# Two products with an adjacency matrix in ten column panels: another order of e's chunks, column halves in the first product, the last panel in three steps

## The chip, the cores and the metric

The kernel runs on one core of a Trainium2 chip. The metric is the device time of one execution in microseconds (us). The median of three runs of the kernel before is 416.85 us (416.01 to 418.59). The trace is of one profiled execution of it.

## The reference

With x of 5120 x 64 and adj of 5120 x 5120, all in float32 (LN is a layer norm over the 64 columns):

```python
h0 = maximum(LN(x), 0)
u  = par_u[0] * par_u[1] * (diag_u[:, None] * h0[:2048] @ W_u) + h0[:2048]
i  = par_i[0] * par_i[1] * (diag_i[:, None] * h0[2048:] @ W_i) + h0[2048:]
e  = concatenate([u, i])
h  = adj @ (adj.T @ e)
out = x + LN(h) * ln_gamma + ln_beta + h0
```

Nearly all of the work is in the two products with adj.

## The kernel before

The 5120 rows are 40 tiles of 128 rows; two neighbouring tiles are a pair, 20 pairs in all. adj is walked in ten panels p of 512 columns. A panel (10.5 MB) is loaded from HBM once, by ten transfers of four tiles (1 MB) on SyncE's queue, into one of two buffers of `work`, and serves both products.

**First product.** `add_pairs` (line 463) accumulates v = e.T @ panel in a bank of PSUM, `v_sum`. The stationary operand is a tile of e (128 x 64) and the moving one a tile of the panel (128 x 512). The even tile of a pair writes PSUM partitions 0 to 63, the odd one 64 to 127, in the two halves of the array's columns. When the 20 pairs are added, ACT copies the 128 x 512 sums to `v_t`, and `flip_v` (line 470) multiplies them with `fold` (two identities on top of each other), which adds the two halves and turns v to have the panel's columns on the partitions (`v_flip`). ACT then copies `v_flip` in four shifted forms into `v_rep`, eleven copies (lines 299 to 305).

**Second product.** VectorE transposes each pair of the panel in place in blocks of 32 x 32 (`turn`, line 355) once `add_pairs` has read it. `wide_step` (line 487) multiplies 32 of the 40 tiles with `v_rep`, 128 matmuls of 32 rows, 64 columns and 512 moving columns, eight side by side in the array. `narrow_step` (line 502) does the other 8 tiles with 64 matmuls of 256 moving columns. VectorE adds each step's sums into `h_acc` (`take_h`, lines 365 and 368). A load of panel p + 2 into a buffer waits for the steps of panel p (line 182).

**Order.** Every engine's queue is written out by hand. On TensorE a panel p runs: two pairs of p, `flip_v(p-1)`, two pairs, `wide_step(p-1)`, five pairs, `narrow_step(p-1)`, eleven pairs. On VectorE: four turns of p, the wide take of p-1, five turns, the narrow take of p-1, eleven turns. After the last panel, `wide_step` and `narrow_step` of panel 9 stand alone.

**Front.** e is made in five chunks of 8 tiles. For a chunk, VectorE takes the row sums and centers (`center_rows`), ACT squares, VectorE sums (`var`), ACT takes the root, VectorE inverts; meanwhile TensorE turns the centered rows (`flip_rows`, line 438), ACT clips and copies them, TensorE multiplies with W (`multiply`, line 451), VectorE scales the product (`take_product`), and GpSimd adds (`add_h`). All four flips use two banks, and each multiply waits until VectorE has taken the product before it.

**Finish.** For each of four groups of 8 tiles TensorE subtracts the row means by a matmul with `center` (line 536), ACT squares, VectorE sums, ACT takes the root, VectorE inverts and scales, GpSimd multiplies with gamma and adds the residual, SyncE stores. The narrow tiles are a fifth group, whose means are subtracted with `center_fold` (line 542); VectorE does its gamma and, after the GpSimd groups, its residual (lines 424 and 427).

Of the kernel before, what the change touches and what calls it, by code (L numbers as in the profile page):

```python
# [6 lines left out]
ALU = mybir.AluOpType  # L7
# [3 lines left out]
P = 128  # L11
# [10 lines left out]
def build(nc, x, adj, W_u, diag_u, par_u, W_i, diag_i, par_i, ln_gamma, ln_beta, out):  # L22
# [16 lines left out]
    FLIP_AT = 2  # L39
    WIDE_AT = 4  # L40
    NARROW_AT = 9

    with ExitStack() as ctx:  # L43
# [16 lines left out]
        v_t = sb("v_t", [P, W])  # L60
        ident = sb("ident", [P, P])
        fold = sb("fold", [P, D])
        center = sb("center", [P, P])
        center_fold = sb("center_fold", [P, D])
        w_both = sb("w_both", [P, 2, D])
# [4 lines left out]
        stat = sb("stat", [P, 5, T])  # L70
# [4 lines left out]
        total, mean, ssq, std, rstd = (stat[:, k, :] for k in range(5))  # L75
# [10 lines left out]
        fin_bank = [v_sum[0], v_sum[1], v_flip, spare, h_sum[0]]  # L86

        x_in = [sem(f"x_in{c}") for c in range(CHUNKS)]
        w_in = sem("w_in")
        diag_in = sem("diag_in")  # L90
# [4 lines left out]
        consts = sem("consts")  # L95
# [68 lines left out]
        def _(sp):  # L164
# [10 lines left out]
            sp.dma_start(diag[:, 0:TU], diag_u.rearrange("(p t) -> p t", t=TU)).then_inc(diag_in, 16)  # L175
            sp.dma_start(diag[:, TU:T], diag_i.rearrange("(p t) -> p t", t=TI)).then_inc(diag_in, 16)
            for c in range(2, CHUNKS):
                load_x(c)
            for p in range(PANELS):
                for k in range(GROUPS):  # L180
# [11 lines left out]
            sp.wait_ge(y_ready, TAIL + 1)  # L192
# [4 lines left out]
        def _(pool):  # L197
            nc.gpsimd.memset(eps[:], EPS).then_inc(eps_ready, 1)
            nc.gpsimd.memset(ident[:], 0.0)
            nc.gpsimd.memset(fold[:], 0.0)  # L200
            nc.gpsimd.memset(center_fold[:], -1.0 / D).then_inc(pool_step, 1)
            pool.wait_ge(pool_step, 1)
            nc.gpsimd.affine_select(out=ident[:], in_=ident[:], compare_op=ALU.not_equal, fill=1.0, base=0,
                                    pattern=[[-1, P]], channel_multiplier=1)
            for tile, fill in ((fold, 1.0), (center_fold, 1.0 - 1.0 / D)):
                nc.gpsimd.affine_select(out=tile[:], in_=tile[:], compare_op=ALU.not_equal, fill=fill, base=0,
                                        pattern=[[-1, D]], channel_multiplier=1)
            nc.gpsimd.memset(center[:], 0.0).then_inc(pool_step, 1)
            pool.wait_ge(pool_step, 2)
            nc.gpsimd.memset(center[0:D, 0:D], -1.0 / D).then_inc(pool_step, 1)  # L210
            pool.wait_ge(pool_step, 3)
            nc.gpsimd.memset(center[D:P, D:P], -1.0 / D).then_inc(pool_step, 1)
# [353 lines left out]
```

## Time and profile before

| what | us |
|---|---|
| the profiled execution | 416.06 |
| its span, first to last instruction | 414.3 |
| TensorE busy | 384.1 |
| VectorE busy | 291.3 |
| ScalarE busy | 60.7 |
| GpSimd busy | 38.0 |

Busy time says how full an engine is, not who holds up the end. For that the profile follows the chain of work that ended last, back from the last instruction. In its rows a number is the start in us, the next the duration in us, then the engine, what was written and the line. A matmul in float32 is two instructions in the trace, so a count of x256 stands for 128 matmuls. PEld is TensorE's loading of stationary operands, which runs beside its matmuls.

### The profile page before, as it was taken

The page shows a single profiled execution, that of the slowest core. Times are in us where ns is not written, and L with a number is a line of the kernel's source. Part 1 is how long each engine was busy: PE and PEld are TensorE (multiplying, and loading weights), DVE is VectorE, ACT ScalarE, POOL GpSimd, SP SyncE. Part 2 cuts the span into 40 slices and gives each one's busy share as a digit, 9 for nine tenths or more (in the row PEclk, how much of TensorE's full clock was granted, in tenths as well). Part 3 has the DMA queues.
Part 4 walks back from the last instruction along what each step waited for, and adds up shares of the span by engine and source line. Part 5 has one row for each costly group of instructions (what it writes and reads, how often), then busy time and mean ns, then how long its engine had stood idle before and what let it go on. Part 6 is the DMA issues. An engine that isn't in the chain of part 4 may idle for free.

```text
span 414.3 us, 10511 instructions
## 1 busy us (share of the span) xinstructions
PE 384.1 (93%) x4868; PEld 165.9 (40%) x4868; DVE 291.3 (70%) x339; ACT 60.7 (15%) x152; POOL 38.0 (9%) x47
## 2 busy tenths in 40 slices
PE   3895999999999999999999999999999999998770
PEld 2342344343434434343443434344343434434370
DVE  4739985990994699199469919946991994694254
ACT  4220120040012004001200400120040022004021
POOL 4332940000000000000000000000000000000036
PEclk9997999999999999999999999999999999999995
DMA  7999995992997599299759929975992997000003
GB/s 211 387 387 387 386 387 200 387 387 75 368 385 264 174 387 386 75 369 387 261 180 385 387 70 371 386 258 179 387 386 70 372 388 256 2 2 2 2 11 117
DMA packets 55820, 108.31 MB, mean 261 GB/s; under 512 B 2752, under 2 KB 3776, under 8 KB 55776
## 3 DMA queue, kind: packets, MB, share of 16 engines
q1 hardware_dynamic: 55104, 107.51, 71.3%
q8 instruction: 38, 0.62, 0.6%
q10 hardware_dynamic: 608, 0.07, 0.1%
q0 software_dynamic: 64, 0.07, 0.1%
q14 instruction: 6, 0.05, 0.0%
HBM read 106.32 MB, written 1.31 MB: 260 GB/s over the span
## 4 chain that ended last, share of the span: by engine, by line
PE 88%; DVE 3%; POOL 3%; issue 2%; DMA 1%; ACT 1%; ACTq 1%; POOLq 0%; DVEq 0%
PE v_sum L463 42%; PE h_sum L487 34%; PE h_sum L502 9%; PE v_flip L470 3%; POOL work L252 1%; DMA w_both<-L_gnn_W_i_dram 1%; DVE work L355 1%; PE h_sum L451 1%; POOL xr L254 1%; DVE h_acc L368 0%; DVE e L346 0%; POOLq L43 0%; POOL e L231 0%; PE h_sum L438 0%; ACTq L261 0%
## 5 line engine op out<-in xcount | busy, mean ns | idle before, releaser
L355 DVE STREAM_TRANSPOSE work<-work 128x1024 f32<-128x1024 f32 x200 | 227.6, 1205 | 0.8 <-POOL xr L238 0.8
L463 PE MATMUL v_sum<-work,e 128*64 128x512 f32 x800 | 182.7, 606 | 0.1
L487 PE MATMUL h_sum<-work,v_rep 32*64 32x512 f32 x2560 | 139.9, 589 | 0.6 <-ACT v_rep L299 0.6
L368 DVE TENSOR_TENSOR h_acc<-h_sum,h_acc 128x512 f32<-128x512 f32 (+1 forms) x72 | 35.1, 550 | 94.3 <-PE h_sum L487 90.4
L463 PEld LDWEIGHTS v_sum<-work,e 128*64 128x64 f32 x800 | 55.1, 139 | 109.3 <-issue 108.1
L487 PEld LDWEIGHTS h_sum<-work,v_rep 32*64 32x64 f32 x2560 | 56.9, 132 | 82.1 <-issue 81.3
L294 ACT COPY v_t<-v_sum 128x512 f32<-128x512 f32 x10 | 5.9, 585 | 279.8 <-PE v_sum L463 279.8
L502 PE MATMUL h_sum<-work,v_rep 32*64 32x256 f32 x1280 | 37.1, 377 | 2.6 <-DVE h_acc L368 2.6
L252 POOL TENSOR_TENSOR work<-work,gamma 128x512 f32<-128x512 f32 x4 | 5.5, 1375 | 343.9 <-DVE work L420 343.9
L502 PEld LDWEIGHTS h_sum<-work,v_rep 32*64 32x64 f32 x1280 | 28.7, 131 | 14.7 <-issue 7.3
L305 ACT COPY v_rep<-v_flip 32x256 f32<-32x256 f32 x80 | 29.0, 363 | 1.2
L451 PE MATMUL h_sum<-w_both,v_rep 64*128 64x64 f32 x80 | 8.1, 365 | 7.3 <-DVE e L346 6.9
L470 PEld LDWEIGHTS v_flip<-fold,v_t 128*128 128x128 f32 x80 | 9.7, 191 | 8.9 <-issue 7.3
L470 PE MATMUL v_flip<-fold,v_t 128*128 128x64 f32 x80 | 11.1, 281 | 0.7 <-ACT v_t L294 0.7
L451 PEld LDWEIGHTS h_sum<-w_both,v_rep 64*128 64x128 f32 x80 | 7.4, 270 | 10.4 <-issue 9.6
L438 PE MATMUL h_sum<-ident,h_acc 128*128 128x128 f32 x20 | 4.2, 348 | 6.3 <-DVE h_acc L328 6.3
L231 POOL TENSOR_TENSOR e<-e,h_acc 128x512 f32<-128x512 f32 x5 | 6.4, 1272 | 20.0 <-DVE e L346 20.0
L365 DVE COPY h_acc<-h_sum 128x512 f32<-128x512 f32 (+1 forms) x8 | 3.9, 550 | 5.4 <-PE h_sum L487 5.4
L337 DVE RECIPROCAL stat<-stat 128x8 f32<-128x8 f32 x5 | 1.0, 201 | 9.4 <-ACT stat L273 9.3
L438 PEld LDWEIGHTS h_sum<-ident,h_acc 128*128 128x128 f32 x20 | 2.8, 176 | 10.0 <-issue 8.9
L299 ACT COPY v_rep<-v_flip 128x256 f32<-128x256 f32 x10 | 3.7, 372 | 20.6 <-PE v_flip L470 20.6
L238 POOL TENSOR_TENSOR xr<-xr,beta 128x512 f32<-128x512 f32 x5 | 6.4, 1275 | 0.4
(58 smaller groups left out, 83.9 us busy)
## 6 DMA issues: line engine op xcount, KB each, us to landing
work<-adj_dram SPq DMA_DIRECT2D x100, 1024.0 KB, 14.3
xr<-x_dram SPq DMA_DIRECT2D x5, 256.0 KB, 5.2
out_dram<-xr SPq DMA_DIRECT2D x8, 128.0 KB, 1.8
out_dram<-xr SPq DMA_DIRECT2D x1, 256.0 KB, 2.1
w_both<-L_gnn_W_u_dram ACTq DMA_DIRECT2D x2, 16.0 KB, 5.1
w_both<-L_gnn_W_i_dram ACTq DMA_DIRECT2D x2, 16.0 KB, 5.2
gamma<-L_gnn_ln_gamma_dram POOLq DMA_DIRECT2D x1, 32.0 KB, 5.2
beta<-L_gnn_ln_beta_dram POOLq DMA_DIRECT2D x1, 32.0 KB, 5.3
```

The costliest lines, as they stand in the source:

```text
L231: nc.gpsimd.tensor_tensor(e[:, chunk(c), :], e[:, chunk(c), :], hv[:, chunk(c), :], ALU.add).then_inc(e_ready, 1)
L238: nc.gpsimd.tensor_tensor(xr[:, chunk(c), :], xr[:, chunk(c), :], over_tiles(beta[:], CHUNK), ALU.add).then_inc(xr_ready, 1)
L252: nc.gpsimd.tensor_tensor(z, z, over_tiles(gamma[:], 8), ALU.mult).then_inc(fin_gamma, 1)
L305: last = nc.scalar.copy(v_rep[SQ * g:SQ * g + SQ, s], blocks[SQ * q:SQ * q + SQ])
L355: nc.vector.transpose(pair, pair).then_inc(pair_turned, 1)
L368: nc.vector.tensor_tensor(rows, sums, rows, ALU.add).then_inc(h_taken, 1)
L438: last = nc.tensor.transpose(h_sum[c % 2][:, P * k:P * k + P], hv[:, first:first + 2, :].rearrange("p t d -> p (t d)"), ident[:])
L451: last = nc.tensor.matmul(h_sum[2 + odd][:, D * k:D * k + D], turned[d, c % 2, k, :], w_both[d, kind, :], start=True, stop=True)
L463: last = nc.tensor.matmul(v_sum[p % 2][D * h:D * h + D, :], e[:, 2 * u + h, :], work[:, p % 2, 2 * u + h, :], start=u == 0, stop=u == PAIR ...
L470: last = nc.tensor.matmul(v_flip[:, D * j:D * j + D], v_t[:, P * j:P * j + P], fold[:], start=True, stop=True)
L487: last = nc.tensor.matmul(h_sum[g][D * h:D * h + D, 0:WIDE * SQ].rearrange("d (t r) -> d t r", r=SQ), v_rep[SQ * g:SQ * g + SQ, s, jb, :], ...
L502: last = nc.tensor.matmul(h_sum[g][D * h:D * h + D, 0:NARROW * SQ].rearrange("d (t r) -> d t r", r=SQ), v_rep[SQ * g:SQ * g + SQ, s, jb, : ...
```

## The change

- **First product.** Each tile of the panel is now split into two halves of 256 columns. Both halves use the same tile of e; the first writes PSUM partitions 0 to 63, the second 64 to 127. A pair is four matmuls of 256 columns instead of two of 512. v needs no fold: `v_t` is 128 x 256, and `flip_v` is two transposes.
- **Order of a panel.** `wide_step(p-1)` still follows four pairs of p; `narrow_step(p-1)` now follows all 20 pairs of p, and `flip_v(p)` follows it. VectorE's narrow take stands behind 16 turns.
- **Front.** x chunks and the first loads of adj alternate on SyncE's queue; the loads of diag go to ACT's queue and those of par to GpSimd's. Centering is one operation less per chunk, the multiply uses a block-diagonal W (`w_two`) with four matmuls instead of eight, and each flip has a bank of its own. The first three chunks are flipped and multiplied ahead of the first pairs; the other two between pairs.
- **Last panel.** Its second product runs in three steps: the first 8 tiles of each half of the wide tiles, the second 8, and the narrow ones, with the takes and the finish of earlier groups between them. For the narrow group gamma is folded into a second set of matmuls with `center_fold`, and its residual waits for no other group.

The core of the diff:

```diff
-            for p in range(1, PANELS):
-                add_pairs(p, 0, FLIP_AT)
-                flip_v(p - 1)
-                add_pairs(p, FLIP_AT, WIDE_AT)
+            flip_v(0)
+            for p in range(1, PANELS):
+                add_pairs(p, 0, WIDE_AT)
                 wide_step(p - 1)
-                add_pairs(p, WIDE_AT, NARROW_AT)
+                add_pairs(p, WIDE_AT, PAIRS)
                 narrow_step(p - 1)
-                add_pairs(p, NARROW_AT, PAIRS)
-            flip_v(PANELS - 1)
-            wide_step(PANELS - 1)
-            narrow_step(PANELS - 1)
+                flip_v(p)
...
-                    for h in range(2):
-                        last = nc.tensor.matmul(v_sum[p % 2][D * h:D * h + D, :], e[:, 2 * u + h, :],
-                                                work[:, p % 2, 2 * u + h, :], start=u == 0, stop=u == PAIRS - 1)
+                    for t in range(2 * u, 2 * u + 2):
+                        for h in range(2):
+                            last = nc.tensor.matmul(v_sum[p % 2][D * h:D * h + D, 0:W // 2], e[:, t, :],
+                                                    work[:, p % 2, t, W // 2 * h:W // 2 * h + W // 2],
+                                                    start=t == 0, stop=t == T - 1)
...
-                for j in range(JB):
-                    last = nc.tensor.matmul(v_flip[:, D * j:D * j + D], v_t[:, P * j:P * j + P], fold[:],
-                                            start=True, stop=True)
+                for k in range(JB // 2):
+                    last = nc.tensor.transpose(v_flip[:, P * k:P * k + P], v_t[:, P * k:P * k + P], ident[:])
...
             load_x(0)
             load_x(1)
-            for c in range(2, CHUNKS):
-                load_x(c)
+            for k in range(CHUNKS - 2):
+                load(0, k)
+                load_x(k + 2)
...
+            pe.wait_ge(h_taken, G * LAST_STEP)
+            pe.wait_ge(pair_turned, PAIRS * PANELS)
+            pe.wait_ge(gamma_ready, 1)
+            add_part(h_sum, 0, range(4))
+            add_part(late, 1, range(1))
+            pe.wait_ge(h_taken, G * (LAST_STEP + 1))
+            center_group(0)
+            center_group(1)
+            add_part(late, 1, range(1, 4))
+            pe.wait_ge(fin_scaled, 2)
+            add_narrow(range(2))
+            pe.wait_ge(h_taken, G * (LAST_STEP + 2))
+            center_group(2)
+            center_group(3)
+            add_narrow(range(2, 4))
+            pe.wait_ge(h_taken, G * (LAST_STEP + 3))
```

The new functions of the last panel, `add_part` (its matmuls have 256 columns; `add_narrow` is alike) and VectorE's `take_part`:

```python
def add_part(banks, part, rounds):
    for n in rounds:
        if part == 0:
            pe.wait_ge(v_ready, G * last_p + n + 1)
        for jb in range(JB):
            for g in range(G):
                for h in range(2):
                    last = nc.tensor.matmul(
                        banks[g][D * h:D * h + D, 0:WIDE // 2 * SQ].rearrange("d (t r) -> d t r", r=SQ),
                        v_rep[SQ * g:SQ * g + SQ, SHIFTS[n], jb, :],
                        rows_of(last_p, WIDE * h + WIDE // 2 * part, WIDE // 2, g,
                                G * jb + (g - SHIFTS[n]) % G),
                        start=n == 0 and jb == 0, stop=n == G - 1 and jb == JB - 1)
        if n == G - 1:
            last.then_inc(step_done, 1)

def take_part(banks, part, first, count):
    dve.wait_ge(step_done, LAST_STEP + part + 1)
    for g in range(G):
        rows = h_acc[:, first:first + count, g, :]
        sums = banks[g][:, 0:count * SQ].rearrange("p (t r) -> p t r", r=SQ)
        nc.vector.tensor_tensor(rows, sums, rows, ALU.add).then_inc(h_taken, 1)
```

Three places in the queues. The first is TensorE at the start: L438 (now L477) flips a chunk's rows, L451 (now L488) multiplies a chunk with W, L463 (now L500) adds tiles of panel 0 to v. Before:

```order
L438 MATMUL h_sum<-ident,h_acc 128x128 x8
L451 MATMUL h_sum<-w_both,v_rep 128x64 x16
L463 MATMUL v_sum<-work,e 64x512 x4
L438 MATMUL h_sum<-ident,h_acc 128x128 x4
L463 MATMUL v_sum<-work,e 64x512 x4
L451 MATMUL h_sum<-w_both,v_rep 128x64 x8
L463 MATMUL v_sum<-work,e 64x512 x4
```

And now:

```order
L477 MATMUL h_sum<-ident,h_acc 128x128 x8
L488 MATMUL h_sum<-w_two,v_rep 128x128 x8
L477 MATMUL v_sum<-ident,h_acc 128x128 x4
L488 MATMUL h_sum<-w_two,v_rep 128x128 x4
L500 MATMUL v_sum<-work,e 64x256 x8
L477 MATMUL v_flip<-ident,h_acc 128x128 x4
L500 MATMUL v_sum<-work,e 64x256 x8
L488 MATMUL h_sum<-w_two,v_rep 128x128 x4
```

Chunk 2's flip and multiply now stand ahead of the first pairs, and the multiply for chunk 3 behind the fourth pair.

The second place is TensorE within the panel loop, from the first pairs of a panel on: L487 (now L524) is the wide step, L502 (now L539) the narrow step, L470 (now L508) the turn of v. Before:

```order
L463 MATMUL v_sum<-work,e 64x512 x4
L487 MATMUL h_sum<-work,v_rep 64x512 x128
L463 MATMUL v_sum<-work,e 64x512 x10
L502 MATMUL h_sum<-work,v_rep 64x256 x64
L463 MATMUL v_sum<-work,e 64x512 x26
L470 MATMUL v_flip<-fold,v_t 128x64 x4
```

And now:

```order
L500 MATMUL v_sum<-work,e 64x256 x16
L524 MATMUL h_sum<-work,v_rep 64x512 x128
L500 MATMUL v_sum<-work,e 64x256 x64
L539 MATMUL h_sum<-work,v_rep 64x256 x64
L508 MATMUL v_flip<-ident,v_t 128x128 x2
```

The narrow step and the turn of v moved behind the panel's last pair, and the turn became two matmuls.

The third place is VectorE from the last takes of the loop on: L355 (now L376) turns pairs, L368 (now L389) takes a step's sums (16x32 the wide step's, 8x32 the narrow step's), L434 takes the first part of the last panel. Before:

```order
L355 STREAM_TRANSPOSE work<-work 128x1024 x5
L368 TENSOR_TENSOR h_acc<-h_sum,h_acc 128x8x32 x4
L355 STREAM_TRANSPOSE work<-work 128x1024 x11
L368 TENSOR_TENSOR h_acc<-h_sum,h_acc 128x16x32 x4
L368 TENSOR_TENSOR h_acc<-h_sum,h_acc 128x8x32 x4
```

And now:

```order
L376 STREAM_TRANSPOSE work<-work 128x1024 x12
L389 TENSOR_TENSOR h_acc<-h_sum,h_acc 128x8x32 x4
L376 STREAM_TRANSPOSE work<-work 128x1024 x4
L434 TENSOR_TENSOR h_acc<-h_sum,h_acc 128x8x32 x4
L438 TENSOR_REDUCE fin<-work 128x8 x2
```

The narrow take of panel 8 now stands behind twelve of the turns that follow the wide take, and four turns of panel 9 stand behind it.

## Rows read from the trace of the kernel before

**Rows 1.** The page: the chain's shares by engine, and transfers in 40 slices.
```profile
PE 88%; DVE 3%; POOL 3%; issue 2%; DMA 1%; ACT 1%; ACTq 1%; POOLq 0%; DVEq 0%
...
GB/s 211 387 387 387 386 387 200 387 387 75 368 385 264 174 387 386 75 369 387 261 180 385 387 70 371 386 258 179 387 386 70 372 388 256 2 2 2 2 11 117
```
**Rows 2.** The chain in order of time (start, duration, what), the front.
```profile
14.86 3.61 PE v_sum L463 x8
18.47 0.66 PE h_sum L438 x4
...
31.51 4.62 DVE work L355 x4
...
36.91 1.97 PE h_sum L451 x16
38.89 10.52 PE v_sum L463 x40
```
**Rows 3.** The same chain, one panel, and the last wide step within the loop.
```profile
49.41 1.03 PE v_flip L470 x8
...
52.31 13.92 PE h_sum L487 x256
66.23 4.44 PE v_sum L463 x20
70.67 3.64 PE h_sum L502 x128
74.31 11.31 PE v_sum L463 x52
...
342.01 13.92 PE h_sum L487 x256
```
**Rows 4.** Timeline of the finish (start, duration, engine, line; in brackets the idle time before).
```profile
396.22 2.05 PE L536 MATMUL v_sum<-center,h_acc 128*128 128x128 f32 x16
...
397.41 0.60 ACT L314 ACTIVATE work<-v_sum 128x512 f32<-128x512 f32 x1 [17.82 <-PE v_sum L536]
...
398.04 0.69 DVE L416 TENSOR_REDUCE fin<-work 128x8 f32<-128x512 f32 x1 [0.23 <-ACT work L314]
...
398.76 0.30 ACT L316 ACTIVATE fin<-fin,eps 128x8 f32<-128x8 f32 x1 [0.75 <-DVE fin L416]
...
399.10 0.20 DVE L418 RECIPROCAL fin<-fin 128x8 f32<-128x8 f32 x1 [0.37 <-ACT fin L316]
399.33 0.69 DVE L420 TENSOR_TENSOR work<-v_sum,fin 128x512 f32<-128x512 f32 x1
...
399.89 1.90 PE L542 MATMUL h_sum<-center_fold,h_acc 128*128 128x64 f32 x16
...
410.94 0.69 DVE L427 TENSOR_TENSOR xr<-xr,work 128x512 f32<-128x512 f32 x1 [2.56 <-POOL xr L254]
```
**Rows 5.** Timeline of TensorE's weight loads within a panel, one of the pairs'.
```profile
214.07 0.14 PEld L463 LDWEIGHTS v_sum<-work,e 128*64 128x64 f32 x2 [0.28 <-issue]
```
**Rows 6.** Timeline of VectorE within a panel.
```profile
174.98 2.48 DVE L368 TENSOR_TENSOR h_acc<-h_sum,h_acc 128x512 f32<-128x512 f32 x4 [9.79 <-PE h_sum L487]
...
183.06 1.42 DVE L368 TENSOR_TENSOR h_acc<-h_sum,h_acc 128x256 f32<-128x256 f32 x4
184.39 17.01 DVE L355 STREAM_TRANSPOSE work<-work 128x1024 f32<-128x1024 f32 x15
```
**Rows 7.** Timeline of the start, VectorE's first wait for the small loads.
```profile
8.87 0.49 DVE L376 TENSOR_SCALAR diag<-diag,par 128x16 f32<-128x16 f32 x2 [0.89 <-DMA w_both<-L_gnn_W_i_dram]
```
**Rows 8.** TensorE by stretches: length, busy (instructions), granted clock, transfers' share, GB/s.
```profile
36.00:37.00 1.00, 0.09 (x2) 0.50 1.04 385
...
42.50:43.00 0.50, 0.50 (x4) 1.00 1.05 385
```
**Rows 9.** The same view at the end of the last wide step.
```profile
390.00:392.50 2.50, 0.00 (x0) 1.00 0.00 0
```
**Rows 10.** Groups of instructions by line and form: count, busy us, mean ns, idle before.
```profile
L463 PEld LDWEIGHTS v_sum<-work,e 128*64 128x64 f32 x800 | 55.1, 139 | 109.3 <-issue 108.1 <-POOL e L231 0.3
```

More of the change, by code:

```diff
@@ L73, in build @@
         eps = sb("eps", [P, 1])
[L75 removed]
+        total, ssq, std, rstd = (stat[:, k, :] for k in range(4))
         hv = h_acc[:].rearrange("p t g r -> p (t g r)")[:, 0:T * D].rearrange("p (t d) -> p t d", d=D)
@@ L202, in _ @@
+            pool.dma_start(par[:, 1, :], row_of(par_i).to_broadcast([P, 2])).then_inc(par_in, 16)
             pool.wait_ge(pool_step, 1)
             nc.gpsimd.affine_select(out=ident[:], in_=ident[:], compare_op=ALU.not_equal, fill=1.0, base=0,
[L204 to L207, printed above, removed]
@@ L211, in _ @@
             pool.wait_ge(pool_step, 3)
-            nc.gpsimd.memset(center[D:P, D:P], -1.0 / D).then_inc(pool_step, 1)
-            pool.wait_ge(pool_step, 4)
-            for tile, fill in ((fold, 1.0), (center_fold, 1.0 - 1.0 / D)):
-                nc.gpsimd.affine_select(out=tile[:], in_=tile[:], compare_op=ALU.not_equal, fill=fill, base=-D,
-                                        pattern=[[-1, D]], channel_multiplier=1)
+            nc.gpsimd.affine_select(out=center_fold[:, 0, :], in_=center_fold[:, 0, :], compare_op=ALU.not_equal,
+                                    fill=1.0 - 1.0 / D, base=-D, pattern=[[-1, D]], channel_multiplier=1)
@@ L304, in repeat_v @@
                         g = (q + s) % G
-                        last = nc.scalar.copy(v_rep[SQ * g:SQ * g + SQ, s], blocks[SQ * q:SQ * q + SQ])
+                        last = nc.scalar.copy(moved(slice(SQ * g, SQ * g + SQ), s), blocks[SQ * q:SQ * q + SQ])
                     last.then_inc(v_ready, 1)
@@ L443, in multiply @@
                 if c == 0:
-                    pe.wait_ge(w_in, 6 * 16)
+                    pe.wait_ge(w_in, 4 * 16)
                 kind = 0 if CHUNK * c < TU else 1
                 pe.wait_ge(turned_ready, c + 1)
-                at_least(pe, product_taken, 2 * c)
+                at_least(pe, product_taken, c - 1)
                 for k in range(4):
-                    for odd in range(2):
-                        d = slice(D * odd, D * odd + D)
-                        last = nc.tensor.matmul(h_sum[2 + odd][:, D * k:D * k + D], turned[d, c % 2, k, :],
-                                                w_both[d, kind, :], start=True, stop=True)
-                        if k == 3:
-                            last.then_inc(e_product, 1)
+                    last = nc.tensor.matmul(h_sum[2 + c % 2][:, P * k:P * k + P], turned[:, c % 2, k, :],
+                                            w_two[:, kind, :], start=True, stop=True)
+                last.then_inc(e_product, 1)
             def add_pairs(p, first, end):
@@ new lines, in add_narrow @@
+            def add_narrow(rounds):
+                for n in rounds:
+                    for k in range(JB // 2):
+                        for g in range(G):
+                            for h in range(2):
+                                jb = JB // 2 * h + k
+                                last = nc.tensor.matmul(
+                                    h_sum[g][D * h:D * h + D, 0:NARROW * SQ].rearrange("d (t r) -> d t r", r=SQ),
+                                    v_rep[SQ * g:SQ * g + SQ, SHIFTS[n], jb, :],
+                                    rows_of(last_p, 2 * WIDE, NARROW, g, G * jb + (g - SHIFTS[n]) % G),
+                                    start=n == 0 and k == 0, stop=n == G - 1 and k == JB // 2 - 1)
+                    if n == G - 1:
+                        last.then_inc(step_done, 1)
```

210 lines of the change are left out of this document (128 added, 82 removed).

## The prediction, made before the changed kernel ran

> **What bounds the kernel now.** I read the page's chain first: TensorE (PE) carries 88% of it [rows 1], so only PE's time and what PE waits for counts. The chain in order of time then splits the span of 414.3 us into three stretches. The front, from 0 to 52.31, ends where the first wide step starts; here PE waits for e's chunks and for VectorE (DVE): it stands still under four turns of DVE, 4.62 us, and then runs slowly, ten pairs in 10.52 us [rows 2]. The middle repeats: from the wide step at 52.31 to that at 342.01 there are eight panels of 36.21 us, and inside one no row but PE's [rows 3]. The end, 72.3 us to 414.3, holds the wide and narrow steps of panels 8 and 9 and a finish in which DVE, ScalarE (ACT) and GpSimd (POOL) hand work to each other [rows 4]. I cost each stretch apart.
>
> **Middle: column halves.** A pair of tiles was two matmuls of 512 columns, one in each half of the array's columns, each run as two passes. Weight loads come two in 0.14 us, with 0.28 between [rows 5]: about 0.43 is the period of one pass on both halves, and a pair has two. Now a pair is four matmuls of 256 columns, so four periods with half the columns and the same two loads in each. The columns streamed stay the same; the number of loads and matmuls doubles. The nearest row is the narrow step, which streams 256 columns too: 16 periods in 3.64 us [rows 3], 0.2275 each. Every change from one kind of matmul to another has an edge in it: five pairs take 4.44 and thirteen 11.31 [rows 3], so 16 periods more cost 6.87, 0.429 each, and of the 4.44 ten periods are 4.29 and the edge 0.15. Less that edge, narrow has 0.217 a period. So a panel's 80 periods cost 17.36 instead of 40 x 0.429 = 17.16: 0.2 us more. Bounds: 0 (half of 0.429) and 0.2275 - 0.2145 = 0.013 x 80 = 1.0 us a panel. I take 0.2, as the edge is visible in the pairs too.
> The Trainium skill, "TensorE: Matmul & The Clock Gate", Part 1 on the 56 ns gap, gives each matmul a fixed 2.5 ns beyond its columns when the clock is full. By it, the halves would cost 0.1 us a panel and the sum would be 1 us lower.
>
> **Middle: the turn of v and the order.** The fold of v (four matmuls in two passes) took 1.03 us with its edges [rows 3]. Two transposes replace it; four of this kind (L438) took 0.66 at full clock [rows 2], so two take about 0.4: 0.6 less. The loop had six changes of kind per panel and now has five, one edge of 0.15 less. Sum per panel: +0.2 - 0.6 - 0.15, rounded -0.6, so 35.6 us; over eight panels **-4.8 us** (bounds +3 and -6).
> What is costed at nothing: (a) The narrow step now comes after all pairs, so the two last 1 MB loads of a panel are issued eleven pairs, some 10 us, later. SP waits there, and only the next panel's loads are queued behind it, which wait for a later step anyway. They are needed after flip, four pairs, wide step and twelve pairs, 0.4 + 3.6 + 13.9 + 10.4 = 28 us on; two loads of 1.05 MB at 387 GB/s take 5.4 [rows 1]. (b) ACT's copies of v now start four pairs, 3.6 us, ahead of the wide step, where they had two; v's own copy to SBUF hides under the narrow step. (c) On DVE, 12 turns lie between the two takes of h: counted from a wide step's end 2.5 for the take and 12 x 1.135 (15 in 17.01 [rows 6]) make 16.1; PE reaches the narrow step's end at 14.1 + 3.6 = 17.7, so DVE waits 1.6, takes for 1.4, and turns four more by 23.8. The next wide step, at 21.7, needs only the first 16 pairs turned, at 16.1, and the narrow take, at 19.2. If that cover went, each us late would be a us of PE.
>
> **Front.** Bytes first. The page's transfer row has 211 GB/s in its first slice of 10.36 us, 2.19 MB, then 387 [rows 1]. The third x chunk now lies behind two chunks of 0.26 MB and one load of 1.05: 1.83 MB, so at 9.4; the fourth at 12.8, the fifth at 16.2. DVE: center chunk 2 (reduce and one fused operation, 0.70 each by the reduce and multiply of the finish [rows 4]) 9.4 to 10.8, gain 0.5, inverse 0.4, product 0.7 to 12.4. The fused form with two tensor inputs is not in the trace; it lies between the plain 0.70 and 0.87 with the small operation it replaces. PE: the first products wait for W, which landed at 8.87 [rows 7] and now is issued a few tenths later, so 9.2; two at half clock (16 instructions took 1.97 [rows 2]) to 13.2; flip 2 to 14.3; ACT's copy 0.6; product 2 to about 16.3. PE's order puts this product ahead of the first pairs, so pairs start at 16.3, later than the 14.86 of before [rows 2]. From there nothing waits for e: four pairs 3.6, flip 0.6, product 1.1, twice, is 26.9. DVE takes product 4 by 27.7 and then has 13 turns of 1.135 to reach pair 16, at 42.5. PE alone: three chunks more, 10.7, then v's copy and turn 1.0, four pairs 3.6: 42.8. Transfers alone: panel 0 and x, 11.8 MB, land at 35.2, the second group of panel 1 at 40.6, plus two pairs 42.4. Three limits within half a us. The first two pairs of before, at 14.86, took 3.61, twice their four periods of 0.43 [rows 2, 3]; if product 2 and the first pairs still run at half, about 1 us comes on top: wide step 0 at 43.5 instead of 52.31, **-8.8 us**. Bounds: 42.4 by transfers, and 52.3 if the chain of e gives nothing.
>
> **End.** From wide step 8: 13.9 + 16 pairs 14.0 + narrow 3.6 = 31.6. Then a new wait. The last panel's first step wants all 200 pairs turned, and DVE's queue holds the narrow take of panel 8 ahead of the last four turns: 1.42 + 4 x 1.135, with the handovers 6.1 us, after the narrow step. PE has only 0.4 us of flip to fill it, so it stands 5.7 us. That is longer than the stand that ended at 36.91, under 4.62 us of turns [rows 2], behind which the granted clock was 0.50, the half level of 1.2 GHz, and was back at full at 42.5 [rows 8]; 2.5 us without PE at 390 left it at 1.00 [rows 9]. So I expect the first part (16 periods, 3.5 us) at half for the most part: that restart cost 2.8 us (1.97 for the half of it, and 10.52 for 20 periods, 8.6), of which I take 2.7: 6.2. From its end I follow the queues with the finish's durations [rows 4]: takes 1.4; two centerings 1.1 each, to 3.6; ACT square, DVE reduce, root, reciprocal, multiply for two groups to 6.9; PE's second part is done at 6.4 and its first narrow half waits for 6.9; second take to 8.4; groups 2 and 3 centered to 10.5, narrow's rest to 11.6; DVE scale and narrow take to 14.2; two rows of eight folds 1.9 each to 18.1; last scale and add, which no longer wait for POOL as the row at 410.94 did, to 19.85. That row ended at 411.63, 2.67 before the span's end; so 22.5. End: 31.6 + 6.1 + 6.2 + 22.5 = 66.4 against 72.3, **-5.9 us** (bounds: -9 without the clock's fall; 0 if the three steps overlap nothing, as the part at half and the wait alone cost 8.4).
>
> **Sum.** -8.8 - 4.8 - 5.9 = -19.5: span 394.8. The profiled execution took 416.06, 1.76 more than its span, so 396.5. The median of the runs, 416.85, is 0.2% above that execution, so the ratio is 0.95.
>
> **Rivals.**
> *Front gives less* (0.14). PE's order and ACT's order tie the first pairs to chunk 2, whose x now lies behind a 1 MB load; every us of it passes to DVE's turns and to PE. For it: three engines wait for each other in one chain, and the three limits are close. Against: by my times chunk 1 of e is ready at 17.2 and wanted at 21.6, and DVE stands some 2.7 us before product 4. If half or all of the gain is lost: 401 to 405.
> *Halves cost the whole row* (0.10). Without subtracting the edge, +0.8 us a panel more, 404.5. Against: the pairs' own edge.
> *No long stand at the end* (0.05): clock stays full, 394, or the wait too is mostly gone, 391.
> *Loads not hidden: slower* (0.04). If the two loads of 0.14 us came after a period's matmuls instead of under them, the 80 periods of each of ten panels would give 112 us, 508. It decides from 20 / 800 = 25 ns a period on. For it: all 800 load instructions of before, 55.1 us busy [rows 10], use all 128 rows, and they double. Against: the pairs' period of 0.43 is no longer than that of the wide step, 13.92 / 32 = 0.435 [rows 3], whose loads lie in four row groups; exposed loads would show there as 0.14 more.
> The skill's same page, Part 3, says that weight loads overlap running matmuls only where the row group differs, which by itself would speak for this rival, or where the load goes to a background buffer; the trace's equal periods agree with the second.
>
> **How the numbers follow.** Forecast 0.67, with its own bounds 391 to 402; the rest as above. The range that leaves out no more than 2 in 10 holds the forecast, the better end and most of the less-gain cases: 391 to 405. One per cent is about what a measurement of this kernel can tell from no change; only the slow rival lies above it, and 0.02 for a front and halves that both miss: faster 0.94, same 0.02, slower 0.04.
>
> **What would show it.** Wide step 0 at 43.5 in the chain; a panel of 35.6 with loads every 0.217 in L500; no PE wait in the middle; PE waiting about 5.7 us for DVE's turns ahead of L581 and a granted clock of 0.50 behind it; 22.5 us from the first part's end. A panel above 36.2, or a wide step 0 after 48, would make the prediction wrong.

## The result and the profile after

The changed kernel takes 405.76 us (median of four runs, 405.56 to 407.83). The kernel before, timed beside it, takes 417.72 (416.01 to 418.69). The ratio is 0.973, with a 95% interval of 0.969 to 0.977: 2.7% faster, where 396.5 us, a ratio of 0.95, had been forecast, and 0.8 us above the range. The profiled execution is the longest of the four, 407.83 with a span of 406.0; the others have spans near 403.9.

The chain of the page after, which answers to [rows 1]: PE still carries nearly all of it, and VectorE has twice its share.

```profile
PE 89%; DVE 6%; DMA 2%; ACTq 1%; issue 0%; ACT 0%; POOL 0%; DVEq 0%; POOLq 0%
PE v_sum L500 40%; PE h_sum L524 31%; PE h_sum L539 8%; DVE work L376 5%; PE h_sum L581 2%; DMA w_two<-L_gnn_W_i_dram 2%; PE h_sum L488 2%; PE v_sum L581 2%; PE v_flip L508 1%; ACTq L274 1%; PE spare L633 1%; PE v_flip L628 0%; PE v_sum L606 0%; PE h_sum L606 0%; PE h_sum L596 0%
```

I cut the span where the prediction cut it. The chain in order of time (start, duration, what) gives the front, which answers to [rows 2]:

```profile
3.46 2.76 ACTq L274
...
6.26 8.49 DMA w_two<-L_gnn_W_i_dram
...
14.79 3.78 PE h_sum L488 x16
...
20.11 2.07 PE h_sum L488 x8
22.19 2.99 PE v_sum L500 x16
...
34.27 0.69 DVE e L369
34.97 11.71 DVE work L376 x11
...
47.31 2.34 DVE work L376 x2
```

The load of W (ACT's queue, L274, the first of two) stands for 2.76 us at its issue and lands 8.49 us after that. The first products start at 14.79, the first pairs at 22.19, and DVE's turns of panel 0 end ahead of the first wide step at 49.69. The same view, a panel and the last wide step within the loop, answers to [rows 3]:

```profile
49.69 13.99 PE h_sum L524 x256
63.68 13.96 PE v_sum L500 x128
77.65 3.64 PE h_sum L539 x128
81.29 0.37 PE v_flip L508 x2
81.66 3.60 PE v_sum L500 x32
85.26 13.92 PE h_sum L524 x256
...
333.73 13.92 PE h_sum L524 x256
```

From 85.26 to 333.73 lie seven panels of 35.50 us, and nothing but PE is in them. And the end:

```profile
361.61 3.72 PE h_sum L539 x128
...
365.36 1.42 DVE h_acc L389 x4
366.78 4.54 DVE work L376 x4
...
371.41 9.39 PE h_sum L581 x256
380.80 0.20 PE v_sum L581 x4
...
389.87 1.80 PE h_sum L596 x64
```

| stretch | before | predicted | after | measured less predicted |
|---|---|---|---|---|
| front, to wide step 0 | 52.31 | 43.5 | 49.69 | +6.2 |
| eight panels | 289.70 | 284.9 | 284.04 | -0.9 |
| end, from wide step 8 | 72.3 | 66.4 | 72.27 | +5.9 |
| span | 414.3 | 394.8 | 406.0 | +11.2 |

So the middle gave its gain, the front 2.6 us of 8.8, and the end nothing of 5.9. These are the stretches of the longest execution; the median missed the forecast by 9.3 us, not 11.2.

### The profile page after: what moved, and what is told of

Same layout as the page of the kernel before. It is cut to its first block, busy times and chain, and to the rows that moved or that the text cites. A ratio compares the mean times of both kernels' runs of the same rounds, so it can differ in the third digit from the quotient of the medians.

```text
span 406.0 us, 12439 instructions
## 1 busy us (share of the span) xinstructions
PE 380.2 (94%) x5840; PEld 226.1 (56%) x5840; DVE 288.6 (71%) x332; ACT 58.8 (14%) x152; POOL 38.9 (10%) x48
## 4 chain that ended last, share of the span: by engine, by line
PE 89%; DVE 6%; DMA 2%; ACTq 1%; issue 0%; ACT 0%; POOL 0%; DVEq 0%; POOLq 0%
PE v_sum L500 40%; PE h_sum L524 31%; PE h_sum L539 8%; DVE work L376 5%; PE h_sum L581 2%; DMA w_two<-L_gnn_W_i_dram 2%; PE h_sum L488 2%; PE v_sum L581 2%; PE v_flip L508 1%; ACTq L274 1%; PE spare L633 1%; PE v_flip L628 0%; PE v_sum L606 0%; PE h_sum L606 0%; PE h_sum L596 0%
## 5 line engine op out<-in xcount | busy, mean ns | idle before, releaser
L376 DVE STREAM_TRANSPOSE work<-work 128x1024 f32<-128x1024 f32 x200 | 227.6, 1207 | 0.0
L500 PE MATMUL v_sum<-work,e 128*64 128x256 f32 x1600 | 178.9, 383 | 0.0
L500 PEld LDWEIGHTS v_sum<-work,e 128*64 128x64 f32 x1600 | 113.6, 138 | 64.5 <-issue 10.3
L524 PE MATMUL h_sum<-work,v_rep 32*64 32x512 f32 x2304 | 125.9, 589 | 0.5 <-DVE work L376 0.5
L524 PEld LDWEIGHTS h_sum<-work,v_rep 32*64 32x64 f32 x2304 | 50.5, 132 | 71.5 <-issue 70.6
L389 DVE TENSOR_TENSOR h_acc<-h_sum,h_acc 128x512 f32<-128x512 f32 (+1 forms) x64 | 31.2, 551 | 72.1 <-PE h_sum L524 59.5
L308 ACT COPY v_t<-v_sum 128x256 f32<-128x256 f32 x10 | 3.7, 372 | 258.7 <-PE v_sum L500 258.7
L539 PE MATMUL h_sum<-work,v_rep 32*64 32x256 f32 x1152 | 33.4, 378 | 0.0
L539 PEld LDWEIGHTS h_sum<-work,v_rep 32*64 32x64 f32 x1152 | 25.7, 131 | 7.0 <-issue 3.5
L488 PE MATMUL h_sum<-w_two,v_rep 128*128 128x128 f32 x40 | 8.2, 376 | 7.9 <-DMA w_two<-L_gnn_W_i_dram 7.2
L581 PE MATMUL h_sum<-work,v_rep 32*64 32x256 f32 x256 | 9.4, 460 | 5.8 <-DVE work L376 5.8
L488 PEld LDWEIGHTS h_sum<-w_two,v_rep 128*128 128x128 f32 x40 | 7.2, 274 | 9.5 <-DMA w_two<-L_gnn_W_i_dram 7.6
L434 DVE TENSOR_TENSOR h_acc<-h_sum,h_acc 128x256 f32<-128x256 f32 x8 | 2.8, 415 | 9.7 <-PE h_sum L581 9.7
L438 DVE TENSOR_REDUCE fin<-work 128x8 f32<-128x512 f32 x5 | 3.4, 686 | 6.2 <-ACT work L331 6.2
L581 PE MATMUL v_sum<-work,v_rep 32*64 32x256 f32 x128 | 7.3, 376 | 0.0
L581 PE MATMUL spare<-work,v_rep 32*64 32x256 f32 x64 | 7.3, 376 | 0.0
## 6 DMA issues: line engine op xcount, KB each, us to landing
xr<-x_dram SPq DMA_DIRECT2D x5, 256.0 KB, 11.9
```

The costliest lines, as they stand in the source:

```text
L376: nc.vector.transpose(pair, pair).then_inc(pair_turned, 1)
L389: nc.vector.tensor_tensor(rows, sums, rows, ALU.add).then_inc(h_taken, 1)
L488: last = nc.tensor.matmul(h_sum[2 + c % 2][:, P * k:P * k + P], turned[:, c % 2, k, :], w_two[:, kind, :], start=True, stop=True)
L500: last = nc.tensor.matmul(v_sum[p % 2][D * h:D * h + D, 0:W // 2], e[:, t, :], work[:, p % 2, t, W // 2 * h:W // 2 * h + W // 2], start=t ...
L524: last = nc.tensor.matmul(h_sum[g][D * h:D * h + D, 0:WIDE * SQ].rearrange("d (t r) -> d t r", r=SQ), v_rep[SQ * g:SQ * g + SQ, s, jb, :], ...
L539: last = nc.tensor.matmul(h_sum[g][D * h:D * h + D, 0:NARROW * SQ].rearrange("d (t r) -> d t r", r=SQ), v_rep[SQ * g:SQ * g + SQ, s, jb, : ...
```

## The experiments

Each run is compared with the kernel before, timed beside it, whose medians lay between 416 and 419 us. Wide step 0 started between 46 and 50 us in executions with the same order of loads: at 49.69 in the changed kernel's profile, at 48.14, 48.18 and 48.05 in the runs below that change only its last panel (waits by part, stand filled, two steps), at 46.51 in the one that undoes the halves. So the runs are read by their stretches, and time differences under 2 us only with their intervals.

**Halves and turn of v undone.** `add_pairs`, `v_t`, `fold` and the eleven copies as before; all else as changed.

```diff
-                    for t in range(2 * u, 2 * u + 2):
-                        for h in range(2):
-                            last = nc.tensor.matmul(v_sum[p % 2][D * h:D * h + D, 0:W // 2], e[:, t, :],
-                                                    work[:, p % 2, t, W // 2 * h:W // 2 * h + W // 2],
-                                                    start=t == 0, stop=t == T - 1)
+                    for h in range(2):
+                        last = nc.tensor.matmul(v_sum[p % 2][D * h:D * h + D, :], e[:, 2 * u + h, :],
+                                                work[:, p % 2, 2 * u + h, :], start=u == 0, stop=u == PAIRS - 1)
...
-                for k in range(JB // 2):
-                    last = nc.tensor.transpose(v_flip[:, P * k:P * k + P], v_t[:, P * k:P * k + P], ident[:])
+                for j in range(JB):
+                    last = nc.tensor.matmul(v_flip[:, D * j:D * j + D], v_t[:, P * j:P * j + P], fold[:],
+                                            start=True, stop=True)
...
```

> The changed kernel with the first product as before: a pair is two matmuls of 512 columns in the two halves of the array, v is copied with 512 columns and turned by four matmuls with fold; order, front and last panel stay. Theory: a period of 256 columns costs only 2 to 3 ns more than half of one of 512, and the fold costs 0.6 us more than two transposes, so a panel takes 36.1 instead of 35.50 and the whole 5 to 6 us more, about 411. Rival (the halves' doubled loads cost something that the order hides): a panel stays at or below 35.5, 405 or less.

Measured: 409.07 us (408.7 to 410.0), ratio 0.983 (0.981 to 0.984). A panel in its chain:

```profile
46.51 13.92 PE h_sum L535 x256
60.43 13.88 PE v_sum L509 x64
74.31 3.64 PE h_sum L550 x128
77.95 1.03 PE v_flip L518 x8
78.99 3.58 PE v_sum L509 x16
82.57 13.92 PE h_sum L535 x256
```

A panel is 36.06. Against before's 36.21 the order alone gives 0.15, the one edge. Against after, the turn is 1.03 to 0.37, 0.66 less, and the 20 pairs 17.46 to 17.56, 0.10 more. All three parts of the middle are told apart here. The time lies 2 us under the 411 expected, as this execution's wide step 0 came at 46.51, though its loads are ordered as in the changed kernel.

**Waits of the last panel by the pairs that each step reads.** In the changed kernel its first part waits for all 200 turned pairs.

```diff
-            pe.wait_ge(pair_turned, PAIRS * PANELS)
+            pe.wait_ge(pair_turned, PAIRS * last_p + 12)
             pe.wait_ge(gamma_ready, 1)
             add_part(h_sum, 0, range(4))
+            pe.wait_ge(pair_turned, PAIRS * last_p + WIDE)
             add_part(late, 1, range(1))
...
             pe.wait_ge(fin_scaled, 2)
+            pe.wait_ge(pair_turned, PAIRS * PANELS)
             add_narrow(range(2))
```

(`WIDE` is 16, the pairs of the wide tiles.)

> The changed kernel with one edit: each of the three steps of the last panel waits only for the pairs that it reads: the first part for 12 of the panel's 20 turned, the second for 16, the narrow step for all. Theory: the first part then waits only for the narrow take of panel 8, 1.5 us after the narrow step instead of 6.1; TensorE stands too short for its clock to fall, so the first part takes 7.0 us instead of 9.4: 7 us less, about 399. Rival (the wait alone counts, the first part is 9.4 us long for another reason): 4.6 us less, 401. Rival (the finish is bound by VectorE's queue and takes the gain back): under 3 us less.

Measured: 400.06 us (398.76 to 400.87), ratio 0.958 (0.954 to 0.962). TensorE's timeline around the first part (start, duration, line; in brackets the idle time before and what ended it):

```profile
363.63 0.44 PE L508 MATMUL v_flip<-ident,v_t 128*128 128x128 f32 x2
365.29 7.17 PE L581 MATMUL h_sum<-work,v_rep 32*64 32x256 f32 x256 [1.21 <-ACT v_rep L318]
```

The stand falls from 5.79 to 1.21 us, and the first part takes 7.17 us instead of 9.39. From wide step 8 (332.18) to the span's end (397.9) are 65.7 us: 6.6 less than after.

**The stand filled with work.** Thirteen matmuls that nothing reads keep PE busy while DVE turns; the wait stays.

```diff
+            for _ in range(13):
+                nc.tensor.matmul(spare[:, 0:4 * D].rearrange("p (t d) -> p t d", d=D), ident[:], e[:, 0:4, :],
+                                 start=True, stop=True)
             pe.wait_ge(h_taken, G * LAST_STEP)
             pe.wait_ge(pair_turned, PAIRS * PANELS)
```

> The changed kernel with one addition: 13 matmuls of 128 x 128 by 256 columns into a bank that is still unused fill TensorE's stand before the last panel's first part; their results are overwritten. The wait for the last turns stays. Theory (clock): the granted clock stays at 1.00, the first part takes 7.0 us instead of 9.4, and the time falls by 2.4 us to about 403.4. Rival (the first part's length has another cause, such as its banks): no change, 405.8.

Measured: 403.09 us (403.05 to 403.5), ratio 0.966 (0.962 to 0.970).

```profile
363.88 5.78 PE L612 MATMUL spare<-e,ident 128*128 128x256 f32 x26
369.83 7.17 PE L581 MATMUL h_sum<-work,v_rep 32*64 32x256 f32 x256 [0.17 <-issue]
```

The first part starts no sooner, 6.1 us behind the narrow step in both, but it runs at full speed: 2.2 us of after's end are the clock behind the stand. (From wide step 8, at 332.15, to 401.2 are 69.1 us, 3.2 less than after; the other 0.9 is L633, which took 2.70 us in after, partly at the half clock, and 1.80 here.) So of the 6.6 us that the waits by part gain, 2.2 are the clock and 4.6 the shorter stand, 5.79 to 1.21; they make 6.8, but L633 took 0.3 longer there (2.97 us, as L635). TensorE by stretches in the changed kernel (length, busy, granted clock, transfers' share, GB/s) shows the same fall, and answers to [rows 8]:

```profile
369.00:371.40 2.40, 0.00 (x0) 0.54 0.00 0
371.40:376.00 4.60, 4.59 (x88) 0.50 0.01 4
376.00:376.50 0.50, 0.50 (x25) 1.00 0.00 0
```

After 5.8 us without work the clock stands at the half level, 1.2 GHz, for the 4.6 us of work shown.

**The last panel in two steps, as before.** `wide_step(9)` and `narrow_step(9)` instead of the three parts, with the finish's order of before; the narrow step 8 stays behind all pairs.

```diff
-            add_part(h_sum, 0, range(4))
-            add_part(late, 1, range(1))
...
+            wide_step(last_p)
+            narrow_step(last_p)
...
```

> The changed kernel with the last panel's second product and the finish of its groups put back to one wide and one narrow step as in the kernel before; front, column halves and panel order stay, and so does gamma in the last group's matmuls. Its wide step needs only 16 of the last panel's pairs turned. Theory (the wait for all 200 turns and the half clock behind it took back what the three steps give): TensorE waits 1.5 us instead of 6.1 and stays at full clock, and the end is about 2 us shorter than with three steps: about 404. Rival (the three steps give the 6 us that were forecast and the rest was lost elsewhere): 4 to 6 us longer, 410 to 412.

Measured: 406.24 us (404.3 to 406.88), ratio 0.974 (0.972 to 0.977), the same as after, and not the 2 us less that were expected; from wide step 8 (332.01) to 405.0 are 73.0 us. It has its own fall: its narrow step waits for DVE and takes 5.26 us instead of 3.7, at a granted clock of 0.50 up to 385.

```profile
365.12 13.99 PE L513 MATMUL h_sum<-work,v_rep 32*64 32x512 f32 x256 [1.21 <-ACT v_rep L318]
381.75 5.26 PE L528 MATMUL h_sum<-work,v_rep 32*64 32x256 f32 x128 [2.64 <-DVE h_acc L385]
```

So the three steps with their wait for all pairs cost as much as the two steps: what they overlap, the stand and the clock take back. The clock's fall in the two steps was not to be read from the kernel before, where a wait of nearly this length, at 390, left it at 1.00 [rows 9]; what decides it stays open.

**All of x ahead of the first 1 MB load.**

```diff
-            for k in range(CHUNKS - 2):
-                load(0, k)
-                load_x(k + 2)
+            for c in range(2, CHUNKS):
+                load_x(c)
...
-                for k in range(CHUNKS - 2 if p == 0 else 0, GROUPS):
+                for k in range(GROUPS):
```

> The changed kernel with one edit: all five x chunks are issued ahead of the first 1 MB load, as in the kernel before. Theory (transfers): the small loads of W and diag and the third x chunk are late because three 1 MB loads are issued among them; with x first, W lands near 9 instead of 14.8, the third x chunk well before 9, the pairs start at about 16 instead of 22.2, wide step 0 at 43 to 44 instead of 49.7, and the time falls by 5 to 6 us to about 400. Rival (chain of e): the hand-overs between the engines set the start of the pairs whatever the transfers do; less than 1 us changes, about 405.

Measured: 405.02 us (404.16 to 407.04), ratio 0.971 (0.966 to 0.975); missed. W is issued on ACT's queue at 3.45, and the first 1 MB load now at 3.08: ACT takes 2.76 us to issue the two loads of W of the items (4.20 in after), W opens the products only at 13.47, and the pairs start at 19.78 instead of 22.19. Wide step 0 came at 47.42, after a wait for a 1 MB load. The time is what the rival gave, about 405, but not for its reason, the handovers between the engines.

**The first products without W of the items.** The chunks of users wait for their own W alone.

```diff
-                act.dma_start(w_two[D * half:D * half + D, 1, D * half:D * half + D], W_i).then_inc(w_in, 16)
+                act.dma_start(w_two[D * half:D * half + D, 1, D * half:D * half + D], W_i).then_inc(w_items_in, 16)
...
-                    pe.wait_ge(w_in, 4 * 16)
+                    pe.wait_ge(w_in, 2 * 16)
+                if CHUNK * c == TU:
+                    pe.wait_ge(w_items_in, 2 * 16)
```

> The changed kernel with one edit: the first two products wait for W_u alone, which was issued first and landed 6.6 us after its issue, near 8.3; W_i, which landed at 14.8, is awaited only ahead of product 2. The order of all transfers stays. It tells the late W apart from the late x chunk. Theory (both late, W binds first and x by some 3 us less): products 0 and 1 start near 10, flip 2 at 15.5 when chunk 2 is centered, pairs at 19 to 20 instead of 22.2: 2 to 3 us less, about 403. If W alone is the cause: 5 to 6 us less, 400. If x alone: no change, 405.8.

Measured: 407.3 us (406.51 to 407.74), ratio 0.975 (0.972 to 0.979), no gain over after; missed. The products start at 10.81, but the next flip stands for the third x chunk. VectorE's timeline:

```profile
14.26 0.69 DVE L351 TENSOR_REDUCE stat<-xr 128x8 f32<-128x512 f32 x1 [4.38 <-DMA xr<-x_dram]
```

Pairs start at 21.26 and wide step 0 at 49.53, as after. Two loads, W and the third x chunk, are late side by side: freeing one alone gains little.

**Both: the loads as in the kernel before.** The loads of diag again on SyncE, between the second and third chunk of x, all x ahead of the 1 MB loads, and only W on ACT's queue; so every small load that e's chain waits for is issued ahead of the first 1 MB load.

```diff
-            for k in range(CHUNKS - 2):
-                load(0, k)
-                load_x(k + 2)
+            sp.dma_start(diag[:, 0:TU], diag_u.rearrange("(p t) -> p t", t=TU)).then_inc(diag_in, 16)
+            sp.dma_start(diag[:, TU:T], diag_i.rearrange("(p t) -> p t", t=TI)).then_inc(diag_in, 16)
+            for c in range(2, CHUNKS):
+                load_x(c)
...
-                for k in range(CHUNKS - 2 if p == 0 else 0, GROUPS):
+                for k in range(GROUPS):
...
-            act.dma_start(diag[:, 0:TU], diag_u.rearrange("(p t) -> p t", t=TU)).then_inc(diag_in, 16)
-            act.dma_start(diag[:, TU:T], diag_i.rearrange("(p t) -> p t", t=TI)).then_inc(diag_in, 16)
```

> The changed kernel with the order of the loads of the kernel before: diag again between the second and third chunk of x on SP, all of x ahead of the first 1 MB load, and ScalarE issues only W; so every small load is issued ahead of the first 1 MB load. Theory (the 1 MB loads bound the front once the small loads are out of their way): W lands near 9 us, the first products start near 9.2, the first pairs near 16, but wide step 0 still starts at 46 to 48, with a wait of PE or VectorE for a load of panel 0 or 1 ahead of it; time as with x alone put first, 404 to 405 us. Rival (the landing of W and x sets the whole front, and the transfers had only been late with them): wide step 0 at 43 to 44, time 400 to 401 us.

Measured: 403.46 us (403.18 to 404.62), ratio 0.967 (0.963 to 0.971). TensorE's timeline of the start:

```profile
8.93 3.78 PE L487 MATMUL h_sum<-w_two,v_rep 128*128 128x128 f32 x16 [1.14 <-DMA w_two<-L_gnn_W_i_dram]
...
15.24 1.95 PE L499 MATMUL v_sum<-work,e 128*64 128x256 f32 x16
...
30.07 1.95 PE L499 MATMUL v_sum<-work,e 128*64 128x256 f32 x16 [0.29 <-DMA work<-adj_dram]
32.68 1.95 PE L499 MATMUL v_sum<-work,e 128*64 128x256 f32 x16 [0.67 <-DMA work<-adj_dram]
...
44.48 1.95 PE L499 MATMUL v_sum<-work,e 128*64 128x256 f32 x16 [1.65 <-DMA work<-adj_dram]
46.35 13.99 PE L523 MATMUL h_sum<-work,v_rep 32*64 32x512 f32 x256
```

W opens the products at 8.93, and the pairs start at 15.24: e's chain is now what the prediction had made it (9.2 and 16.3). And still wide step 0 starts at 46.35, because from the seventh 1 MB load to the twelfth PE waits for all but one, for the last until 44.48. The transfers are the bound, as the theory had it.

**At most three loads in flight.** The same with SyncE waiting, in panels 0 and 1, for the load three before.

```diff
+                    n = GROUPS * p + k - 3
+                    if p < 2 and n >= 0:
+                        sp.wait_ge(adj_in[n // GROUPS][n % GROUPS], 16)
                     load(p, k)
```

> The run f4_loads_as_before with one wait more on SyncE: in panels 0 and 1 a 1 MB load is issued only when the load three before it has landed, so at most three are in flight instead of the five to six that 15 us from issue to landing at 388 GB/s make (5.8 MB). In f4_loads_as_before the twelfth load, the last that wide step 0 needs, landed at 44.4 us, where the bytes issued up to it would have been moved by 40.6. Theory (loads in flight share the transfers, so bytes of later loads go ahead of a load's last ones; about 1.5 MB of them at 44.4): with three in flight less than half of that, the twelfth load lands 1.5 to 2.5 us sooner, 42 to 43 us, wide step 0 at 44 to 45, time 401 to 402 us. Rival (the transfers simply start late, and their rate is the bound): landing and wide step 0 as before, 403.5 us, or later if three in flight don't fill the transfers, which the GB/s of the slices would show under 380.

Measured: 403.08 us (402.99 to 403.35), ratio 0.967 (0.963 to 0.970): no different from the run above, and in that missed. Its chain shows the loads that end each other, three apart:

```profile
18.62 8.27 DMA work<-adj_dram
...
26.91 8.10 DMA work<-adj_dram
...
35.02 8.11 DMA work<-adj_dram
...
43.18 1.95 PE v_sum L502 x16
45.13 13.92 PE h_sum L526 x256
```

The load that wide step 0 needs last, the twelfth, landed at 43.14 instead of 44.43, less than the 1.5 to 2.5 us expected. Three loads take 8.1 us, 2.7 each: 1.05 MB at 388 GB/s, so the transfers are full all the while.

**The combinations with the waits by part.** Three runs put the waits by part on top of x first, of x first with the split W, and of the loads as before; a fourth adds the limit of three loads.

> The changed kernel with two edits together: x ahead of the 1 MB loads, and each step of the last panel waiting only for the pairs that it reads. Theory: the two gains lie in different stretches and add, 5.5 + 7: about 393. If either is taken back by the other (a shorter front only moving the wait), 396 to 400.

Measured: 398.45 us (396.3 to 401.13), ratio 0.957 (0.952 to 0.961); wide step 0 at 47.36.

> The same two edits and the wait for W_u alone ahead of the first two products. Theory: with x first W is no longer the last to land by much, so this adds under 1 us: 392 to 393. If W still binds the start, 2 us less than with the two edits alone.

Measured: 398.49 us (397.37 to 398.65), ratio 0.956; wide step 0 at 47.03.

> The order of loads of the run f4_loads_as_before together with the waits of the last panel by the pairs that each step reads. Theory (the 1 MB loads bound the front): wide step 0 at 46 to 48, the first part of the last panel at full clock in 7.2 us, time 397 to 398.5 us, as with x alone put first. Rival (W and x bound the front): wide step 0 at 43 to 44, time 393 to 394.5 us.

Measured: 397.07 us (395.64 to 398.15), ratio 0.950 (0.945 to 0.955); wide step 0 at 45.15, without the limit and yet as early as with it.

> The run b3_loads_wait with the same wait on SyncE, at most three 1 MB loads in flight in panels 0 and 1. Theory (loads in flight share the transfers): wide step 0 at about 44 instead of 45 to 46, 395 to 396 us. Rival (the rate is the bound): 397 us, as b3_loads_wait.

Measured: 397.72 us (397.18 to 398.43), ratio 0.954 (0.951 to 0.957); wide step 0 at 45.42. So the limit on loads in flight can't be told from no change, and the 1.3 us of the single run above lie within what two executions differ by. The four intervals overlap; all four are faster than both kernels of this study. The expectations of the first two, 393 and 392 to 393 us, had still counted on a front without the transfers' limit, and missed by that; the fourth's 395 to 396 us missed with the limit of three loads.

## Why the prediction was off

**Front: the step "Bytes first" failed.** It let the loads land in the order of their bytes: the third x chunk "at 9.4", W, "issued a few tenths later, so 9.2", and the second group of panel 1 "at 40.6". VectorE's and PE's rows after say otherwise:

```profile
14.03 0.69 DVE L350 TENSOR_REDUCE stat<-xr 128x8 f32<-128x512 f32 x1 [3.61 <-DMA xr<-x_dram]
...
14.79 3.78 PE L488 MATMUL h_sum<-w_two,v_rep 128*128 128x128 f32 x16 [7.21 <-DMA w_two<-L_gnn_W_i_dram]
```

The third chunk landed at 14.03 and W at 14.75. In the page's list of issues (line, engine, count, KB each, median us from issue to landing) of the changed kernel, x takes 11.9 and W of the items 8.5; in the kernel before they took 5.2 each.

```profile
xr<-x_dram SPq DMA_DIRECT2D x5, 256.0 KB, 11.9
...
w_two<-L_gnn_W_i_dram ACTq DMA_DIRECT2D x2, 16.0 KB, 8.5
```

The runs isolate it: with the small loads issued first, products and pairs start at 8.93 and 15.24; a 1 MB load issued 0.4 us ahead of W is enough to bring back the late landing (products at 13.47) and ACT's slow issue (2.76 us for the two loads, 1.26 with them first). A load waits with those in flight, also with those of another engine's queue. The Trainium skill, "DMA: Bandwidth & Descriptors", "Issuing engines are not separate DMA queues", says that transfers started from ScalarE, SyncE or GpSimd run on the same 16 DMA engines and interleave; W behind SyncE's loads, 8.49 us after its issue here, agrees.

The same step mis-sized the transfers' limit, "42.4". It had the bytes up to the second group of panel 1, 13.9 MB, landed at 40.6. With the small loads out of the way the twelfth load landed at 44.43. The transfers' row of that run, from 0 to 50 us in slices of 1.25:

```profile
GB/s 0 128 301 37 47 268 396 393 383 385 382 393 387 388 378 393 388 398 375 387 382 385 393 387 385 382 392 388 387 387 380 392 388 390 380 388 380 382 390 387
```

The first six slices move 0.98 MB by 7.5 us, then 388 GB/s for 36.9 us make 14.3: 15.3 MB by 44.43. 1.4 MB of them belong to loads issued later, which share the transfers. With three in flight the same sum by 43.14 gives 14.8 MB, 0.9 too many. That bytes of later loads are counted in is worked out from these rows; how the engines share them was not tried further. So the earliest wide step 0 seen is 43.2 + 1.9 = 45.1, in the four runs with the small loads first 45.1 to 46.4, and no run reached the forecast of 43.5, though e was ready in time. Of the miss of 6.2 us, 2.9 lie between the forecast and 46.35, the transfers; 3.3 lie between 46.35 and 49.69. Those 3.3 are not the late small loads alone, as the three runs that change only the last panel have the same loads and wide step 0 at 48.05 to 48.18. There it is a 1 MB load that PE waits for last, as in the run with the stand filled:

```profile
46.24 1.95 PE L500 MATMUL v_sum<-work,e 128*64 128x256 f32 x16 [1.10 <-DMA work<-adj_dram]
```

So about 1.5 of the 3.3 us are what this execution had beyond those three. By the medians the order of the loads is worth 2.3 us (405.76 to 403.46), and 3.0 where the waits by part are in (400.06 to 397.07); the intervals of the ratios just touch in both. The rival "front gives less" had this place (its reason, chunk 2's x behind a 1 MB load) but called it one in seven.

**Middle: right, by its own steps.** A panel was to take 35.6 and takes 35.50. The turn saved 0.66 for a predicted 0.6, the edge 0.15 as predicted, and the halves cost 0.10 for 0.2. A period is 0.2158 us, 13.96 less the 0.15 of edge over 64, and nowhere in the loop did PE wait; the loads of stationary operands, twice as many, stayed hidden. By the Trainium skill's page "TensorE: Matmul & The Clock Gate", Part 1, the halves were to cost 0.1; here that price was the right one, and the 0.2 that I had drawn from the narrow step's edge too high.

**End: a mis-sized term, not a wrong mechanism.** The stand was to be 5.7 us under the narrow take and four turns, and is 5.79; the clock was to fall to 0.50 and cost 2.7, and costs 2.2 here, 1.7 to 2.9 in the five profiles with this stand of 5.79. What failed is the term "the first part (16 periods, 3.5 us)". It has 128 float32 matmuls (x256 in the trace), eight side by side, in two passes each: 32 periods of 0.2158, 6.9 us, and 7.17 measured at full clock. With the fall it takes 9.39 where I had 6.2. The same slip sits in "PE's second part is done at 6.4": it is done 9.05 after the first part's end (380.80 to 389.85), and the stretch from there to the span's end is 25.2 where 22.5 stood. 3.2 and 2.7 are the 5.9 us by which the end missed; L633 at a lower clock added 0.9 to the second, which other rows of it made good. The row for it was at hand: the narrow step, 64 matmuls of the same width, takes 3.64 [rows 3], so 128 take twice that.

**Together.** The misses of front and end lie on one side, 6.2 and 5.9, less the 0.9 that the middle gave beyond: 11.2 us of span. The range, made for one of them at a time, reached 8.5 us up. A wide step 0 after 48, named as a sign of being wrong, was there.

## What to carry to other kernels

A small load that a chain waits for belongs ahead of the first large one, on every queue: W, issued 0.4 us behind it, opened the products 4.5 us later here, and freeing one of two such loads gained little. Work out a step's time from a measured step with the same matmuls (count times row), not from a count of periods; and where a step is split to overlap its finish, let each piece wait only for what it reads, or the stand and the half clock behind it cost what the overlap gives. When a wait is removed, ask what the transfers alone would allow, with the bytes of loads already in flight counted in.

## What was not expected of the hardware

An engine's own issue can stand: ACT took 2.76 us to issue one 16 KB load behind SyncE's 1 MB loads, where the same line takes 0.6 ahead of them (the longer of its two issues took 1.9 to 3.3 in five other executions with this order), and everything behind it on ACT, the table load and the first square, moved with it.

The granted clock also falls inside the finish, and not in every execution. In the run with the waits by part the narrow group's two sets of matmuls (L630 and L635, sixteen instructions each) follow each other at once, yet TensorE by stretches says:

```profile
388.80:390.80 2.00, 2.00 (x18) 1.00 0.03 8
390.80:393.80 3.00, 2.96 (x16) 0.56 0.34 115
```

With the loads as before and the waits by part it was 0.50 from 388 on, and those groups took 2.79 and 3.43 us instead of 2.00 and 1.80: 2.4 us. That execution took 398.15 us with a mean clock of 0.988, and the one of 395.64 had 0.999. So this fall may well be part of the spread between executions; the faster one has no trace that would show it, and what decides the fall stays open.
